# Nine looked-up fields instead of four, no loops, all gathers issued without buffer reuse, and dot products of single samples in four column tiles of TensorE

### What is the reference?

```python
def reference(r_dense, ids, tbl_0, ..., tbl_25, W_top1, b_top1, W_top2, b_top2, W_top3):
    e = jnp.stack([tbl_0[ids[:, 0]], ..., tbl_25[ids[:, 25]]], axis=1)   # (512, 26, 128)
    T = jnp.concatenate([r_dense[:, None, :], e], axis=1)                # (512, 27, 128)
    Z = jnp.einsum('bnd,bmd->bnm', T, T)
    iu0, iu1 = jnp.triu_indices(27, k=1)
    z = Z[:, iu0, iu1]                                                   # (512, 351)
    h = jnp.concatenate([z, r_dense], axis=1)                            # (512, 479)
    h = jnp.maximum(h @ W_top1 + b_top1, 0.0)                            # 512 wide
    h = jnp.maximum(h @ W_top2 + b_top2, 0.0)                            # 256 wide
    return h @ W_top3                                                    # (512, 1)
```

### What does the change do?

Nine fields are looked up and 17 gathered. The ids of the looked-up fields come as one 9 x 512 tile and are spread over 125 partitions by a matmul with a column of the identity, into one bank for VectorE and one for ScalarE, where before 125 copies of a row came by DMA. The raw tables lie in four buffers, the split ones in two. The rows to gather are ordered by half, then field, then sample, so that a transpose of 128 gathered rows is 2 fields of 64 samples; all 68 gathers have buffers of their own and follow one another without a wait, and so do the vectors of all 512 samples. Four transposes fill a bank, which is copied by one engine (two copies where it crosses into the next half). The dot products are made one sample at a time, 29 weights and 27 columns, the four quarters of a half into the four column tiles of one bank, and are lifted into `pairs` by copies of 29 x 96 once per 64 samples; four banks hold dots, and `pairs` has two buffers. Every loop is written out. The order on TensorE is given at the end of the diff; the layers of a tile have PSUM banks that nothing else uses after the look-ups.

```diff
-HOT = [4, 7, 8, 11]
+HOT = [4, 7, 8, 11, 12, 15, 20, 21, 22]
...
+def last_group(half):
+    return ((half + 1) * NG - 1) // BLOCKS
+def by_scalar(group):
+    return group < 8 or group % 2 == 1
+def emptied_by_scalar(groups):
+    return sum(by_scalar(g) for g in range(groups))
+def segments(group):
+    out = []
+    for i in range(BLOCKS):
+        half, field = divmod(group * BLOCKS + i, NG)
+        if out and out[-1][0] == half:
+            out[-1][2] += 1
+        else:
+            out.append([half, field, 1, i * HALF])
+    return out
...
+        found = ps("found", [P, 2, BANK])
+        turned = ps("turned", [P, 2, BANK])
+        early = ps("early", [P, 2, BANK])
+        layers = ps("layers", [P, 2, BANK])
+        def dots(half):
+            bank = (early, found)[half % 4 // 2][:, half % 2, :]
+            return bank.rearrange("p (g c) -> p g c", c=QUAD)
+        h1_ps = [layers[:, i // 2, i % 2 * TILE:(i % 2 + 1) * TILE] for i in range(N1)]
+        h2_ps = [layers[:, o, 2 * TILE:3 * TILE] for o in range(N2)]
+        y_ps = layers[0:1, 0, 3 * TILE:4 * TILE]
...
+        def empty_turned(copy, group):
+            for half, field, n, col in segments(group):
+                src = turned[:, group % 2, col:col + n * HALF].rearrange("p (f s) -> p f s", s=HALF)
+                dst = vecs[:, half * HALF:(half + 1) * HALF, FIRST + field:FIRST + field + n]
+                last = copy(dst.rearrange("p s f -> p f s"), src)
+            return last
+        def lift(engine, copy, half, quads, low_done, done):
+            tile = half // 2
+            src = dots(half)
...
+                at = half % 2 * HALF + j * PER
+                return slice(at, at + PER)
             for q in range(4):
                 for j in quads:
-                    col = V * j + LOW + q
-                    cols = dots[QUAD * j:QUAD * j + V + COPIES, m % 2, :, col:col + 4 * (SLOTS - 1) + 1:4]
-                    dst = pairs[QUAD * q:QUAD * q + V + COPIES, :, samples(j)]
+                    cols = src[QUAD * j:QUAD * j + ROWS, :, LOW + q:LOW + q + 4 * (SLOTS - 1) + 1:4]
+                    dst = pairs[QUAD * q:QUAD * q + ROWS, tile % 2, :, samples(j)]
                     last = copy(dst, cols.rearrange("p g t -> p t g"))
                 if q == 0:
-                    last.then_inc(spread_low, 1)
-            engine.wait_ge(spread_low, 8 * t + m + 1)
+                    last.then_inc(low_done, 1)
+            engine.wait_ge(low_done, half + 1)
             for j in quads:
-                cols = dots[QUAD * j:QUAD * j + 2, m % 2, :, V * j + 1:V * j + 3]
-                last = copy(pairs[0:2, 0:2, samples(j)], cols.rearrange("p g t -> p t g"))
+                cols = src[QUAD * j:QUAD * j + 2, :, 1:3]
+                last = copy(pairs[0:2, tile % 2, 0:2, samples(j)], cols.rearrange("p g t -> p t g"))
             last.then_inc(done, 1)
...
-            sp.wait_ge(rows_found, 1)
-            for h in range(2, HALVES):
-                for c in range(CHUNKS):
-                    sp.wait_ge(landed[h % 2 * CHUNKS + c], h // 2 * 16)
-                sp.wait_ge(rows_ready, 16 * (h - 1))
-                sp.dma_start(rows[:, h % 2, :], all_rows[:, h, :]).then_inc(rows_ready, 16)
-                if h == 2:
-                    sp.dma_start(w1p_sb[:, :, :], w1_pairs).then_inc(w1_in, 16)
-                    sp.dma_start(w1d_sb[:, :], w1_dense).then_inc(w1_in, 16)
-                    sp.dma_start(w2_sb[:, :, :], w2).then_inc(w2_in, 16)
...
-            nc.gpsimd.memset(vecs[:, :, :, V + COPIES:QUAD], 0.0).then_inc(pad_zero, 1)
-            nc.gpsimd.memset(pairs[:, :, :], 0.0).then_inc(pairs_free, 1)
-            def gather(half):
-                for c in range(CHUNKS):
-                    nc.gpsimd.indirect_dma_start(
-                        gathered[:, half, c, :], None, table,
-                        bass.IndirectOffsetOnAxis(rows[:, half, c:c + 1].bitcast(u32), 0),
-                    ).then_inc(landed[half * CHUNKS + c], 16)
-            pool.wait_ge(rows_ready, 16)
-            gather(0)
-            gather(1)
-            with pool.Fori(1, TILES) as t:
-                for half in range(2):
-                    pool.wait_ge(rows_ready, 32 * t + 16 * half)
-                    pool.wait_ge(turned_ready, 8 * t - 4 + 4 * half)
-                    pool.sem_inc(half_begun, 1)
-                    gather(half)
...
+            pool.wait_ge(rows_ready, 1)
+            for c in range(CHUNKS):
+                nc.gpsimd.indirect_dma_start(
+                    gathered[:, c, :], None, table,
+                    bass.IndirectOffsetOnAxis(rows[:, c:c + 1].bitcast(u32), 0),
+                ).then_inc(landed[c], 16)
...
+            def spread_ids(f):
+                if f >= 2:
+                    pe.wait_ge(onehot_dve, 2 * (f - 1))
+                    pe.wait_ge(distance_ready, (KH - KD) * (f - 1))
+                chosen = pick[:, f:f + 1].to_broadcast([NH, HP])
+                nc.tensor.matmul(early[0:HP, f % 2, :], chosen, hot_ids_r[:, :], start=True, stop=True)
+                nc.tensor.matmul(layers[0:HP, f % 2, :], chosen, hot_ids_r[:, :], start=True, stop=True
+                                 ).then_inc(ids_spread, 1)
...
+            def turn(group):
+                if group >= 2:
+                    emptied(group - 1)
+                for c in range(group * GROUP, (group + 1) * GROUP):
+                    pe.wait_ge(landed[c], 16)
+                    at = c % GROUP * P
+                    last = nc.tensor.transpose(turned[:, group % 2, at:at + P], gathered[:, c, :], ident[:, :])
...
-            def group_products(m, groups):
-                half, k = divmod(m, PIECES)
-                for g in groups:
-                    at = k * PS + g * GROUP
-                    group = vecs[:, half, at:at + GROUP, :]
-                    last = nc.tensor.matmul(dots[:, m % 2, g, 0:GROUP * V], group.rearrange("p s v -> p (s v)"),
-                                            group[:, :, 0:V], start=True, stop=True)
-                return last
-            def dot_products(t, m):
-                half, k = divmod(m, PIECES)
-                pe.wait_ge((vecs_dve, vecs_act)[half], 4 * t + k + 1)
-                if m >= 2:
-                    pe.wait_ge(pairs_dve, 8 * t + m - 1)
-                    pe.wait_ge(pairs_act, 8 * t + m - 1)
-                group_products(m, range(GROUPS)).then_inc(dots_ready, 1)
-            def dense_share(t, i):
-                nc.tensor.matmul(h1_ps[i], w1d_sb[:, i * P:(i + 1) * P],
-                                 extra[:, DENSE, bass.ds(t * TILE, TILE)], start=True, stop=False)
-            def begin_mlp(t):
-                pe.wait_ge(found_out, NH)
-                pe.wait_ge(y_out, t + 1)
-                pe.wait_ge(w1_in, 32)
-                dense_share(t, 0)
-                dense_share(t, 2)
-            def mlp(t, last_tile=False):
-                def second_layer(o, i):
+            def dot_products(half):
+                emptied(last_group(half) + 1)
+                if half >= 4:
+                    pe.wait_ge(pairs_dve, half - 3)
+                    pe.wait_ge(pairs_act, half - 3)
+                bank = dots(half)
+                for g in range(PER):
+                    for j in range(4):
+                        s = half * HALF + j * PER + g
+                        last = nc.tensor.matmul(bank[QUAD * j:QUAD * j + ROWS, g, 0:V], vecs[:, s, 0:ROWS],
+                                                vecs[:, s, 0:V], start=True, stop=True)
+                last.then_inc(dots_ready, 1)
...
+            def first_layer(t):
+                if t:
+                    pe.wait_ge(y_out, t)
+                else:
+                    pe.wait_ge(w1_in, 32)
+                    pe.wait_ge(dense_in, 16)
+                for i in range(N1):
+                    out = slice(i * P, (i + 1) * P)
+                    nc.tensor.matmul(h1_ps[i], w1d_sb[:, out], dense_sb[:, t * TILE:(t + 1) * TILE],
+                                     start=True, stop=False)
+                    if i == 0:
+                        pe.wait_ge(pairs_dve, 2 * t + 2)
+                        pe.wait_ge(pairs_act, 2 * t + 2)
+                    for s in range(SLOTS):
+                        last = nc.tensor.matmul(h1_ps[i], w1p_sb[:, s, out], pairs[:, t % 2, s, :],
+                                                start=False, stop=s == SLOTS - 1)
+                    if i == 1:
+                        last.then_inc(h1_first, 1)
+                last.then_inc(h1_second, 1)
...
-            with pe.Fori(0, TILES - 1) as t:
-                pe.wait_ge(vecs_dve, 4 * t + 1)
-                transposes(t, 4)
-                pe.wait_ge(extra_cols, t + 1)
-                dot_products(t, 0)
-                dot_products(t, 1)
-                transposes(t, 5)
-                dot_products(t, 2)
-                dot_products(t, 3)
-                transposes(t, 6)
-                dot_products(t, 4)
```

(213 more changed lines are left out.)

288 lines of the change are left out of this document (76 added, 212 removed).

### What does the profiler show before the change?

The page is one execution under the profiler, slowest core; times in us unless marked ns, Lnnn a source line. Parts: engine busy times, 40 slices in busy tenths (PEclk is TensorE's granted clock), DMA queues, the critical chain, the costliest instruction groups (busy, mean ns, idle before and its releaser), DMA issues.

```text
span 219.6 us, 2695 instructions
## 1 busy us (share of the span) xinstructions
PE 144.0 (66%) x745; PEld 122.2 (56%) x745; DVE 93.9 (43%) x372; ACT 99.1 (45%) x383; POOL 86.5 (39%) x96
## 2 busy tenths in 40 slices
PE   0078593882496849963086769641689399589696
PEld 0065471761395838853075638541588387479595
DVE  1745652512778102471376013730862025964411
ACT  2066261832799400281399000840984003986600
POOL 4787771575006750177117720674067500000000
PEclk9999969587559695895569958995556959955569
DMA  2445599321000210011001110111011100000000
GB/s 52 151 147 180 165 260 238 143 62 52 3 0 28 59 48 1 0 54 54 25 0 48 53 32 0 36 52 43 0 31 52 48 0 1 1 1 3 0 0 0
DMA packets 6013, 11.65 MB, mean 53 GB/s; under 512 B 3084, under 2 KB 3084, under 8 KB 5877
## 3 DMA queue, kind: packets, MB, share of 16 engines
q0 software_dynamic: 2816, 5.77, 9.1%
q1 hardware_dynamic: 3058, 5.53, 8.5%
q10 hardware_dynamic: 130, 0.26, 0.5%
HBM read 11.52 MB, written 0.00 MB: 52 GB/s over the span
## 4 chain that ended last, share of the span: by engine, by line
PE 45%; ACT 22%; issue 14%; another core or an unknown queue 8%; DMA 7%; DVE 2%; SPq 1%
ACT pairs L533 20%; PE spare L286 8%; PE dots L314 7%; DMA hot_sb<-hot_table 7%; PE turned L293 7%; PE spare L358 7%; PE spare L343 5%; PE dots L358 5%; PE turned L358 3%; ACT vecs L533 2%; PE spare L329 1%; DVE pairs L199 1%; ACT hot_high L533 0%; PE spare L382 0%
## 5 line engine op out<-in xcount | busy, mean ns | idle before, releaser
L254 POOL DMA_INDIRECT gathered<-table,rows x88 | 84.8, 963 | 86.6 <-issue 56.6
L533 ACT ACTIVATE pairs<-dots 29x24 f32<-29x24 f32 (+1 forms) x320 | 63.8, 199 | 32.0 <-remote 17.9
L314 PE MATMUL dots<-vecs 128*128 128x108 f32 x256 | 45.7, 340 | 35.4 <-ACT pairs L533 30.4
L199 DVE COPY pairs<-dots 29x24 f32<-29x24 f32 x256 | 49.0, 192 | 45.4 <-remote 22.7
L314 PEld LDWEIGHTS dots<-vecs 128*128 128x128 f32 x256 | 41.1, 246 | 38.4 <-DVE pairs L205 21.9
L286 PE MATMUL spare<-onehot,hot_high 125*128 125x512 f32 x32 | 13.7, 587 | 20.3 <-ACT hot_high L533 13.2
L293 PE MATMUL turned<-ident,gathered 128*128 128x128 f32 (+3 forms) x121 | 26.3, 306 | 0.0
L293 PEld LDWEIGHTS turned<-ident,gathered 128*128 128x128 f32 (+3 forms) x121 | 18.1, 163 | 8.2 <-issue 6.1
L286 PEld LDWEIGHTS spare<-onehot,hot_high 125*128 125x128 f32 x32 | 8.7, 284 | 23.5 <-issue 20.0
L358 PE MATMUL dots<-pairs,w1p_sb 128*128 128x128 f32 x48 | 11.6, 354 | 10.9 <-issue 10.8
L358 PE MATMUL spare<-pairs,w1p_sb 128*128 128x128 f32 x96 | 16.0, 331 | 3.6 <-ACT pairs L533 2.1
(11 more groups left out here) (39 smaller groups left out, 89.4 us busy)
## 6 DMA issues: line engine op xcount, KB each, us to landing
hot_sb<-hot_table SPq DMA_DIRECT2D x4, 500.0 KB
w1p_sb<-w_pairs SPq DMA_DIRECT2D x1, 1536.0 KB
gathered<-table,rows POOLq DMA_INDIRECT x88
hot_ids_sb<-hot_ids SPq DMA_DIRECT2D x3, 250.0 KB
w_sb<-w SPq DMA_DIRECT2D x1, 512.0 KB
extra<-dense_t SPq DMA_DIRECT2D x1, 256.0 KB
w1d_sb<-w_dense SPq DMA_DIRECT2D x1, 256.0 KB
hot_ids_sb<-hot_ids ACTq DMA_DIRECT2D x1, 250.0 KB
```

The costliest lines, as they stand in the source:

```text
L199: last = copy(dst, cols.rearrange("p g t -> p t g"))
L254: nc.gpsimd.indirect_dma_start(gathered[:, half, c, :], None, table, bass.IndirectOffsetOnAxis(rows[:, half, c:c + 1].bitcast(u32), 0),).t ...
L314: last = nc.tensor.matmul(dots[:, m % 2, g, 0:GROUP * V], group.rearrange("p s v -> p (s v)"), group[:, :, 0:V], start=True, stop=True)
L533: return nc.scalar.activation(dst, src, ACT.Copy)
```

### What were the times without the change?

| | |
|---|---|
| median of 3 runs | 220.05 us (219.49 to 221.27) |
| the profiled execution: its own time | 221.41 us |
| the profiled execution: span of the trace | 219.6 us |
| mean granted clock of TensorE | 0.767 of full speed |
| PE busy, matmuls | 144.0 us (66%), x745 |
| PEld busy, weight loads | 122.2 us (56%), x745 |
| DVE busy | 93.9 us (43%), x372 |
| ACT busy | 99.1 us (45%), x383 |
| POOL busy | 86.5 us (39%), x96 |
| chain that ended last | PE 45%; ACT 22%; issue 14%; another core or an unknown queue 8%; DMA 7% |
| DMA | 11.65 MB, mean 53 GB/s |

### What was predicted before the run?

The loop stage was taken to set the time before; after the change, TensorE's own work from 70 us on. Look-ups 70 + layers 38 + turns 6 + dot products 56 + waits 12 = 182 us, range 158 to 214.

### Did it help?

The edit saved 17.0% of the run time.

The change made the kernel faster: 198.22 us median of 10 runs (181.73 to 202.77) against 219.93 us before (218.34 to 221.56). Eight of the ten lie between 195 and 203 us, two near 182 (181.73 and 183.31). Every run over 1.5% above the shortest counts as slow, so the ratio of fast runs, 0.8298 (95% interval 0.8219 to 0.8378), rests on those two alone; the medians of all runs give 198.22/219.93 = 0.90. The profiled execution took 201.65 us, one of the long ones (no trace of a run near 182 us was kept), with a span of 199.8 us and a mean granted clock of 0.795.

A forecast was written before the change was run, and what follows sets the result against it.

The forecast's parts named there:

- TensorE's 30.4 us of waits for ScalarE's copies into `pairs`: Before the dot products of the old kernel: 30.4 of TensorE's 35.4 us idle lasted until ScalarE had spread the dots.
- it also drops the loop borders: In the loop stage: the change removes the loop borders as well; no size of its own was given.
- rarely slowed by its own work: Loop stage of the kernel before: TensorE is the engine slowed there, but rarely by its own work.
- Look-ups end near 70 us, gathers beside them: Look-up stage: nine look-ups from 12 us on end near 70; 68 gathers run beside them to about 90, holding up nothing after.
- the price of 6.3 us for each of the nine: Look-up stage: 4.8 us of TensorE per look-up, about 6.3 us each with ids and a turn.
- The copies: Spreading dots into pairs: 64 copies per engine of 96 elements at 280 ns, 18 us instead of 52.4 on ScalarE.
- The layers: After the look-ups: 6.0 us first layer, 1.95 second, 9.5 a tile with dense share and third, 38 for four tiles.
- The dot products: After the look-ups: 1024 records of 29 weights and 27 columns at 55 ns each, 56 us on TensorE.
- up to 30 us: Dot products: work of four column tiles that overlaps would save up to 30 us.
- The strongest way to be slower: Dot products: narrow records cost as much as wide ones, 122 ns; dots 125 us, kernel 251 us; slower given 0.11.
- 38 + 6 + 56 + 12: After the look-ups: layers 38, nine turns 6, dot products 56, waits for relu, last lift and store 12 us.

### Why the prediction came out right

The forecast was faster, 182 us, range 158 to 214; measured were 198.22 us. The direction and the range held. That the sum came near was luck: two large errors had opposite signs. In the profiled execution the look-ups ended 57 us later than forecast, and what follows them took 39 us less. The runs of 181.73 and 183.31 us meet the forecast still more closely, but no trace of them tells how.

1. **What bounded the kernel before was named only in part.** The forecast read TensorE's 30.4 us of waits for ScalarE's copies into `pairs` as the price of the copies. Part of it was. But with the indirect gathers replaced by plain loads of the same size, the kernel before took 174.64 us instead of 221.65, and those waits fell to 11.0 us with the same copies (52.2 us of them against 52.4). Before these copies ScalarE itself had stood idle for 17.9 us with a releaser that the profile can't name, and with plain loads it had no such wait. The "issue" share of 14% in the chain, and the pauses of all engines at 51 to 58 and 99 to 107 us, were in the profile, and were put down to the borders of the loops ("it also drops the loop borders"). With plain loads and the same loops the pauses are gone. The forecast also said that TensorE was rarely slowed by its own work; it was busy for 119 of the last 175 us.

2. **Look-ups end near 70 us, gathers beside them: this step failed.** The forecast let the 68 gathers run beside the look-ups at no cost. The look-ups ended at 127 us. While the indirect gathers ran (3 to 90 us), TensorE took one matmul per 2.8 us at the worst, and in the whole span it stood in "issue" for 51.8 us. With plain loads of SyncE in their place it stood so for 9.8 us and the look-ups ended at 65.9 us. So the price of 6.3 us for each of the nine was about right: from 10.9 us on they took 6.1 us each, and 5.0 us where nothing held them up.

3. **The copies.** 64 per engine at 280 ns, 18 us on ScalarE, was the forecast; 64 at 243 ns, 15.6 us, was measured, against 52.4 us before. Held.

4. **The layers.** 38 us was forecast. The records busy in them add up to 28.4 + 7.2 + 8.1 + 3.0 = 46.7 us for the four tiles. Mis-sized by 9 us: 4.4 in the first layer's blocks, of which some ran at the lower clock (2.90 us for 12 records instead of 1.50), and 4.0 in the dense share and the third layer, which took 10.2 us and were put at 1.55 us a tile without a row.

5. **The dot products: the term that was mis-sized most.** 55 ns a record and 56 us in all was forecast, 10 ns and 11.3 us measured. The sentence that overlapping column tiles would save "up to 30 us" pointed at it and was too small: two effects multiply. With the samples of one column tile issued one after another a record took 28 ns, where the forecast had put 55, and spread over four tiles 10 ns. The strongest way to be slower, a narrow record as dear as a wide one (122 ns), is refuted by either number.

6. **From the look-ups' end to the kernel's end** 112 us was forecast (38 + 6 + 56 + 12), 72.8 us measured; 45 us too much for the dot products and 9 too little for the layers account for most of it.

**The main cause of the measured outcome**: the new dot products and copies save more than the five added look-ups cost. TensorE is busy 34 us less with dot products (45.7 to 11.3 us) and ScalarE 37 us less with copies (52.4 to 15.6 us), and where no indirect gather disturbs either kernel the change is worth 174.64 - 140.31 = 34 us: the look-ups end some 20 us later, and the four tiles after them take 73 instead of 130 us. How much of this is the dot products, the copies, or the order without loops is not shown, since no run put one of the old forms back.

What kept the measured gain at 220 - 198 = 22 us at the median is the stall: the new kernel takes 58 us less without its indirect gathers (198.2 - 140.3), the kernel before 47 us less (221.65 - 174.64). In its two shortest runs, near 182 us, the new kernel gained 37 us and lost only 42, so that it loses more to gathers than the kernel before is not shown beyond its long runs.

That the losses follow the indirect gathers is shown three times over: plain loads of SyncE (140.31 us), plain loads of GpSimd over the same queue with as many packets and bytes (139.13 us), and 36 gathers moved behind the look-ups, which took the stall with them (look-ups over at 78 us, dot products starved until 128 us, 197.71 us in all). With at most two gathers in flight TensorE's "issue" waits were 29.0 us, but its shortest runs, 184.56 and 187.09 us, were no shorter than those of the new kernel.

What stays open is how an indirect gather keeps TensorE from its next instruction, and why the time of the new kernel jumps between 182 and 203 us. That the gathers hold back instructions on their way to TensorE is not shown: of the DMA packets of kind "instruction" that follow TensorE's pace, the first came at its 91st matmul record with gathers and at its 93rd and 92nd with plain loads, and two came while the kernel before was gathering. The plain loads also read neighbouring rows, and those of GpSimd are faster to issue, so the form of the transfer, the rows that it reads and the length of time that it lasts were changed together.

### What carries over to other kernels?

Where all engines pause at once and the profile calls it "issue", look at what GpSimd gathers at that time, and replace the gathers by plain loads of the same size in an experiment: the difference is what they really cost, here 47 us in the kernel before and 42 to 58 us in the new one, far beyond their own bytes. If packets of the instruction queues seem to be missing in such a stretch, count how far the engine is in its program when the next one comes, with gathers and without, before calling them late. To move a long row of indirect gathers beside other work moves the stall and does not remove it. Many small matmuls with under 32 weights are worth placing in the four column tiles in turn: 512 single-sample products cost 11.3 us against 45.7 for 128 products of four samples with three quarters thrown away.

### What did the runs show of the hardware?

- Beside indirect gathers of 128 rows of 512 bytes, 1.25 us apart, TensorE took matmuls 2.8 us apart at the worst and stood in "issue" for 51.8 us; beside plain loads of the same size for 9.8 us (SyncE, 174 GB/s up to 35 us) and 10.1 us (GpSimd).
- A matmul of 29 weights and 27 columns (two records): 57 ns in the same column tile again and again, 20 ns over four tiles in turn (3.64 and 1.28 us for 64 of them). The Trainium skill, "TensorE: Matmul & The Clock Gate", section "Part 3: Packing small matmuls — row/col tiling", gives 2.38 times for three column tiles; four gave 3.64/1.28 = 2.8 here. It also says that weight loads overlap running matmuls only where the row groups differ. Here all matmuls use all rows, each weight load was recorded with 106 to 115 ns, and 128 records still went by in 1.28 us, 10 ns apart, so loads overlapped running matmuls; the measurement decides.
- The mean granted clock rose from 0.795 to 0.926 in the same kernel with plain loads of SyncE for the gathers; in the stall, from 35 to 100 us, it was 0.53, close to the lower of its two levels (1.2 GHz).
